# A guard against zero norms as a maximum over pairs, a later split of W1, and a new order behind the last scores

**Profile.** One profiled execution on the slowest core, in us unless ns is written; L12 is line 12 of the kernel. 1 busy time (PEld: TensorE's weight loads), 2 busy tenths in 40 slices (PEclk: granted clock), 3 DMA queues, 4 the chain that ended last, 5 costly groups with the idle time before them and its releaser, 6 DMA issues.

```text
span 1741.1 us, 89711 instructions
## 1 busy us (share of the span) xinstructions
PE 1578.5 (91%) x36892; PEld 1278.8 (73%) x36892; DVE 1380.0 (79%) x1952; ACT 1284.1 (74%) x2008; POOL 1070.1 (61%) x783
## 2 busy tenths in 40 slices
PE   7897688999999999999999999999999999999977
PEld 3575466777777778777777777777777787787765
DVE  5576776788888888887888888888878888888843
ACT  4794465678777788777788778788777787787853
POOL 2203565577766768667668676677766777667631
PEclk9898798999999999999999999999999999999988
DMA  3000123222324222323222332222342223232220
GB/s 121 2 0 13 42 63 92 66 67 52 85 68 114 65 52 68 88 69 100 59 71 68 78 102 67 70 68 54 85 109 70 64 52 88 68 75 67 49 69 26
DMA packets 75733, 116.84 MB, mean 67 GB/s; under 512 B 17294, under 2 KB 27276, under 8 KB 74764
## 3 DMA queue, kind: packets, MB, share of 16 engines
q1 hardware_dynamic: 75660, 115.99, 26.7%
HBM read 19.04 MB, written 1.05 MB: 12 GB/s over the span
## 4 chain that ended last, share of the span: by engine, by line
PE 76%; issue 10%; DVE 10%; ACT 3%; DVEq 1%; DMA 0%; POOL 0%; ACTq 0%; SPq 0%; POOLq 0%
PE ps L623 10%; PE ps L888 10%; PE ps L740 9%; PE ps L743 8%; PE ps L744 8%; PE ps L815 7%; DVE norm L1533 5%; PE ps L864 5%; PE ps L947 3%; PE ps L903 3%; PE ps L808 2%; PE ps L905 2%; PE ps L904 2%; DVE arena L1560 2%; PE ps L612 1%
## 5 line engine op out<-in xcount | busy, mean ns | idle before, releaser
L425 POOL TENSOR_TENSOR arena<-arena 128x1024 f32<-128x1024 f32 x192 | 456.2, 2376 | 136.3 <-DVE arena L1523 122.5
L434 POOL TENSOR_TENSOR arena<-arena,rnorm 128x1024 f32<-128x1024 f32 x192 | 361.6, 1905 | 232.2 <-ACT rnorm L1159 232.2
L623 PE MATMUL ps<-cst,arena 64*128 64x64 f32 x6656 | 291.0, 230 | 45.7 <-issue 13.9
L623 PEld LDWEIGHTS ps<-cst,arena 64*128 64x128 f32 x6656 | 249.3, 140 | 103.1 <-issue 89.3
L1148 ACT ACTIVATE arena<-ps 128x1024 f32<-128x1024 f32 x192 | 196.9, 1026 | 102.4 <-DVE arena L1523 101.3
L1519 DVE TENSOR_TENSOR arena<-ps,rope 128x1024 f32<-128x1024 f32 x192 | 233.8, 1218 | 32.6 <-PE ps L744 27.5
L1523 DVE TENSOR_TENSOR arena<-ps,rope 128x1024 f32<-128x1024 f32 x192 | 233.2, 1215 | 0.0
L743 PE MATMUL ps<-wqkv_lo,x_hi 128*128 128x512 f32 x576 | 231.0, 401 | 0.0
L744 PE MATMUL ps<-wqkv_hi,x_hi 128*128 128x512 f32 x576 | 230.7, 401 | 0.0
L1533 DVE TENSOR_REDUCE norm<-arena 128x16 f32<-128x1024 f32 x192 | 224.5, 1210 | 0.2 <-ACT arena L1148 0.2
L740 PE MATMUL ps<-wqkv_hi,x_lo 128*128 128x512 f32 x576 | 204.7, 437 | 0.6 <-issue 0.6
(11 more groups left out here) (120 smaller groups left out, 2805.3 us busy)
## 6 DMA issues: line engine op xcount, KB each, us to landing
v_sb<-v_nat SPq DMA_DIRECT2D x576, 130.0 KB
v_sb<-v_nat SPq DMA_DIRECT2D x192, 65.0 KB
wqkv_sb<-wqkv SPq DMA_DIRECT2D x6, 1536.0 KB, 6.5
v_sb<-v_sb SPq DMA_DIRECT2D x96, 65.0 KB
wo_sb<-wo SPq DMA_DIRECT2D x6, 512.0 KB, 3.9
w_sb<-w SPq DMA_DIRECT2D x6, 341.0 KB, 4.2
x<-xT SPq DMA_DIRECT2D x1, 1024.0 KB, 5.3
scl<-scales SPq DMA_DIRECT2D x6, 128.0 KB, 6.3
```

The lines of the kernel that those rows point to most:

```text
L425: pool.tensor_tensor(t_cos[:, m, j, :], t_cos[:, m, j, :], t_sin[:, j, :], ALU.add)\
L434: pool.tensor_tensor(x, x, rnorm[:, H * j:H * j + H].unsqueeze(2).to_broadcast([P, H, D]), ALU.mult).then_inc(s[done], 1)
L623: mm = pe.transpose(ps[0:width, bank + t, 64 * c:64 * c + 64], src[r], ident[r, r], tile_position=(64 * t, 0))
```

**Old kernel.**

| | before |
|---|---|
| median of 3 runs | 1737.72 us |
| the profiled execution's own time | 1742.95 us |
| its span in the profile | 1741.1 us |
| busy: TensorE / VectorE / ScalarE / GpSimd | 91% / 79% / 74% / 61% |
| granted TensorE clock, mean (1 is full) | 0.968 |
| chain that ended last: TensorE / VectorE / ScalarE | 76% / 10% / 3% |
| of it the sums of squares on VectorE, line 1533 | 5% |

**Computes.**

```python
def l2norm(t):
    return t / jnp.maximum(jnp.linalg.norm(t, axis=-1, keepdims=True), 1e-12)

def attn_layer(x, Wqkv, qs, ksc, Wo):
    q, k, v = (sh(t) for t in jnp.split(x @ Wqkv, 3, -1))
    q = l2norm(q) * qs
    k = l2norm(k) * ksc
    q = q * cos * scale + rotate_half(q) * sin * scale
    k = k * cos * inv + rotate_half(k) * sin * inv
    out = local_attention(q, k, v)          # windows of 32, softmax
    return out.transpose(0, 2, 1, 3).reshape(b, n, INNER) @ Wo

def ffn_layer(x, g, bln, W1, b1, W2, b2):
    mu = x.mean(-1, keepdims=True)
    var = ((x - mu) ** 2).mean(-1, keepdims=True)
    xn = (x - mu) / jnp.sqrt(var + 1e-05) * g + bln
    a, gate = jnp.split(xn @ W1 + b1, 2, -1)
    return a * jax.nn.gelu(gate, approximate=False) @ W2 + b2

for i in range(6):
    x = attn_layer(shift_tokens(x), ...) + x
    x = ffn_layer(shift_tokens(x), ...) + x
```

**Change tried.** The sums of squares are written into the even places of a tile of pairs, whose odd places hold 1e-24 from one memset at the start. The guard, until now a `tensor_scalar` in place, becomes a `tensor_reduce` with a maximum over each pair, into a tile of its own, and the wait for ScalarE's logarithm moves from the sums to the guard. GpSimd splits W1 as the last work of its slot. ScalarE squares the deviations of g - 2 ahead of a copy. Behind the last scores, the order on TensorE, ScalarE and VectorE is new with other banks; ScalarE loads the table of Gelu once, behind the last inverse deviation, instead of twice; and the last network's product goes to a tile of its own.

```diff
-LAST_BANKS = {SLOTS - 3: (0, 2, 3), SLOTS - 2: (5, 1, 0), SLOTS - 1: (2, 3, 6)}
+LAST_BANKS = {SLOTS - 3: (2, 3, 1), SLOTS - 2: (5, 4, 0), SLOTS - 1: (2, 3, 1)}
...
-        norm2 = sb("norm2", [P, 2 * H])
+        norm2 = sb("norm2", [P, 2 * H, 2])
+        normg = sb("normg", [P, 2 * H])
...
+        f_last = take(8192, 3, N)
...
@@ gpsimd, slot
                 if ahead:
-                    if after == 2:
-                        split_up(layer)
                     if more:
                         low(g + 2, 0)
                     if after == 6:
                         split_weights(layer, 1)
                     rotate(g + 1, 1, 1)
+                    if after == 2:
+                        split_up(layer)
...
@@ tensor, behind the last slot
             slot(g, ahead=False)
-            pe.wait_ge(s["o_normed"], CREDIT + 4 * g)
-            variance(g - 2, 0)
             pe.wait_ge(s["centred"], CREDIT + 4 * g + 3)
             attend(g, 0, 0, 6)
             pe.wait_ge(s["centred"], CREDIT + 4 * g + 4)
             attend(g, 0, 1, 2)
+            pe.wait_ge(s["o_copied"], CREDIT + 2 * g)
+            variance(g - 2, 5)
+            pe.wait_ge(s["o_normed"], CREDIT + 4 * g)
+            turn_p(g, 1, 0)
             project_out(g - 1)
-            pe.wait_ge(s["o_normed"], CREDIT + 4 * g + 1)
-            turn_p(g, 1, 6)
             turn_o(g, 0, 2)
-            down(g - LAG)
-            pe.wait_ge(s["att_done"], CREDIT + g)
-            attend(g, 1, 0, 4)
-            attend(g, 1, 1, 6)
-            pe.wait_ge(s["f_done"], CREDIT + g - 2)
-            mean(g - 1, 1)
+            attend(g, 1, 0, 6)
+            attend(g, 1, 1, 0)
             pe.wait_ge(s["f_log"], CREDIT + g - 1)
+            down(g - LAG, 5)
+            mean(g - 1, 4)
+            turn_o(g, 1, 6)
             pe.wait_ge(s["o_copied"], CREDIT + 2 * g + 1)
             last_up(g - 2)
-            turn_o(g, 1, 4)
-            variance(g - 1, 1)
-            project_out(g, 6)
+            variance(g - 1, 4)
+            project_out(g, 0)
+            mean(g, 6)
+            pe.wait_ge(s["f_done"], CREDIT + g - 2)
+            pe.wait_ge(s["f_log"], CREDIT + g)
+            pe.wait_ge(s["att_done"], CREDIT + g + 1)
+            last_up(g - 1)
+            variance(g, 6)
             down(g - 2, 7)
-            mean(g, 4)
-            variance(g, 4)
-            pe.wait_ge(s["f_log"], CREDIT + g)
-            last_up(g - 1)
-            pe.wait_ge(s["att_done"], CREDIT + g + 1)
             last_up(g)
             pe.wait_ge(s["f_done"], CREDIT + g - 1)
             down(g - 1, 7)
             pe.wait_ge(s["f_log"], CREDIT + g + 1)
-            down(g, 4)
+            down(g, 6, f_last)
...
@@ scalar, inverse_norms
-                act.activation(norml[:, :], norm2[:, :], ACT.Ln, scale=2.0 ** 24).then_inc(s["logged"], 1)
+                act.activation(norml[:, :], normg[:, :], ACT.Ln, scale=2.0 ** 24).then_inc(s["logged"], 1)
@@ scalar, slot
+                if norm:
+                    square(g - 2)
                 if att:
                     copy_o(g - 1, 1)
                 if ahead:
                     inverse_norms(g + 1, 0)
                 exps(g, 1, 0)
-                if norm:
-                    square(g - 2)
                 exps(g, 1, 1)
@@ scalar, behind the last slot
-            inverse_deviation(g - 2, 0)
-            copy_p(g, 1, 6)
+            copy_p(g, 1, 0)
+            inverse_deviation(g - 2, 5)
             shift(g - 1)
             copy_o(g, 0, 2)
             round_norm(g - 2)
-            act.preload_act_table_set("gelu_and_others")
-            last_gates(g - 2)
+            copy_o(g, 1, 6)
             square(g - 1)
-            act.preload_act_table_set("natural_log_exp_and_others")
-            copy_o(g, 1, 4)
-            inverse_deviation(g - 1, 1)
+            inverse_deviation(g - 1, 4)
             round_norm(g - 1)
             shift(g)
             square(g)
-            inverse_deviation(g, 4)
+            inverse_deviation(g, 6)
             act.preload_act_table_set("gelu_and_others")
+            last_gates(g - 2)
+            round_norm(g)
             last_gates(g - 1)
-            round_norm(g)
             last_gates(g)
...
@@ vector
+            dve.memset(norm2[:, :, :], 1e-24).then_inc(s["floored"], 1)
...
                 for j in range(2):
                     dve.wait_ge(s["squared"], CREDIT + 2 * n + 1 + j)
-                    dve.wait_ge(s["logged"], CREDIT + n)
-                    dve.tensor_reduce(norm2[:, H * j:H * j + H], sq[:, j, :].rearrange("p (h d) -> p h d", h=H),
+                    dve.wait_ge(s["guarded"], CREDIT + n)
+                    dve.tensor_reduce(norm2[:, H * j:H * j + H, 0], sq[:, j, :].rearrange("p (h d) -> p h d", h=H),
                                       AX.X, ALU.add).then_inc(s["normed"], 1)
                 dve.wait_ge(s["normed"], CREDIT + 2 * n + 2)
-                dve.tensor_scalar(norm2[:, :], norm2[:, :], 1e-24, None, ALU.max).then_inc(s["guarded"], 1)
+                dve.wait_ge(s["logged"], CREDIT + n)
+                dve.tensor_reduce(normg[:, :], norm2[:, :, :], AX.X, ALU.max).then_inc(s["guarded"], 1)
...
@@ vector, behind the last slot
             normalise(g, 0, 0, 6)
             normalise(g, 0, 1, 2)
             residual(g - 1)
-            add(g - LAG)
-            normalise(g, 1, 0, 4)
-            normalise(g, 1, 1, 6)
-            subtract_mean(g - 1, 1)
+            normalise(g, 1, 0, 6)
+            normalise(g, 1, 1, 0)
+            add(g - LAG, 5)
+            subtract_mean(g - 1, 4)
             for b in range(B - LAG):
                 final(b)
+            residual(g, 0)
+            subtract_mean(g, 6)
             last(g - 2)
-            residual(g, 6)
             add(g - 2, 7)
-            subtract_mean(g, 4)
             final(B - 3)
             last(g - 1)
+            last(g, f_last)
             add(g - 1, 7)
             final(B - 2)
-            last(g)
-            add(g, 4)
+            add(g, 6)
             final(B - 1)
```

More of the change, by code:

```diff
@@ L224, in build @@
         w_high wq_ready wk_ready wv_ready rope_even rope_odd x_high x_split q_proj k_proj v_proj squared roped
-        normed guarded logged inverted rope_added q_scaled k_scaled q_turned k_turned q_copied k_copied v_copied v_moved
+        floored normed guarded logged inverted rope_added q_scaled k_scaled q_turned k_turned q_copied k_copied v_copied v_moved
         scored maxed centred exped p_turned p_copied attended recip o_normed
@@ L940, in last_up, with down @@
                 up(ps[:, c, N:2 * N], 0, 1).then_inc(s["f_value_up"], 2)
-            def down(f, bank=1):
+            def down(f, bank=1, gated=f_a):
                 pe.wait_ge(s["f_prod"], CREDIT + 3 * f + 3)
@@ L946, in down @@
                     size = HT[i][1]
-                    mm = pe.matmul(ps[:, bank, 0:N], w2_sb[0:size, i, :], f_a[0:size, i, :],
+                    mm = pe.matmul(ps[:, bank, 0:N], w2_sb[0:size, i, :], gated[0:size, i, :],
                                    start=(i == 0), stop=(i == 2))
@@ L1575, in subtract_mean, with product @@
                 dve.tensor_tensor(f_c, f_x, ps[:, bank, 0:N], ALU.subtract).then_inc(s["f_centred"], 1)
-            def product(f, i, value, count):
+            def product(f, i, value, count, gated=f_a):
                 size = HT[i][1]
-                dve.wait_ge(s["f_down"], CREDIT + f)
+                if gated is f_a:
+                    dve.wait_ge(s["f_down"], CREDIT + f)
                 dve.wait_ge(s["p_h_loaded"], 16 * layer_of(f) + 16)
@@ L1583, in product @@
                 dve.wait_ge(s["f_value_up"], CREDIT + 2 * f + count)
-                dve.scalar_tensor_tensor(f_a[0:size, i, :], value[0:size], par[0:size, L_BA + i:L_BA + i + 1],
+                dve.scalar_tensor_tensor(gated[0:size, i, :], value[0:size], par[0:size, L_BA + i:L_BA + i + 1],
                                          f_g[0:size, i, :], ALU.add, ALU.mult).then_inc(s["f_prod"], 1)
@@ L1637, in _ @@
             rope_products(0, 0, 1)
+            dve.wait_ge(s["floored"], 1)
             norms(0, 0)
@@ L1652, in _, with last @@
             slot(g, ahead=False)
-            def last(f):
+            def last(f, gated=f_a):
                 a, b, c = LAST_BANKS[f]
-                product(f, 2, ps[:, a, N:2 * N], 2)
-                product(f, 0, ps[:, c, 0:N], 2)
-                product(f, 1, ps[:, c, N:2 * N], 2)
+                product(f, 2, ps[:, a, N:2 * N], 2, gated)
+                product(f, 0, ps[:, c, 0:N], 2, gated)
+                product(f, 1, ps[:, c, N:2 * N], 2, gated)
             normalise(g, 0, 0, 6)
```

**Predicted.** The prediction took TensorE with one hole per slot as the bound. Guard 47 to 57 us, split 2, squares nothing and end 5 summed to 54 to 64 us; it took 57, predicting 1681 us, range 1667 to 1702 us.

**Outcome.** The edit saved 3.1% of the run time.

The changed kernel takes 1683.52 us, the median of 4 runs (1680.68 to 1690.8), against 1737.64 us (1737.53 to 1738.82): a ratio of 0.9693 with a 95% interval of 0.9663 to 0.9724, or 54 us less. The profiled execution took 1680.68 us, with a span of 1678.7 us. The profiled execution of before lies 5.3 us above that median, so the two spans, 62.4 us apart, overstate the difference.

The account below looks back on a forecast made before the run.

Parts of the forecast that it names:

- The main cause: End of a slot: VectorE's guard delays the normalised output for which TensorE waits with the second scores; 47 to 57 us.
- That the guard was held: End of a slot: the 32-element guard took 2.18 us, read as held until GpSimd's rotation was done.
- The cost of the reduction: Guard as a reduction of 64: about 0.2 us by the reductions' slope and not held, freeing 1.9 us of VectorE.
- What TensorE gets back: Before the second scores: only TensorE's wait of 1.26 us, in some 37 to 45 slots, 47 to 57 us.
- The split of W1: In six slots: splitting last takes 1.65 us of GpSimd out from ahead of a rotation; 2 us gained.
- The squares ahead of the copy: On ScalarE: squaring the deviations ahead of the copy fills idle time; nothing gained.
- Behind the last scores: At the end: last output projection some 6 us sooner, part given back by gates after one table load; 5 us net.
- The other side: Reduction held by GpSimd like the guard, split delaying the scaling 1.65 us in six slots: about 1747 us; slower: 0.03.

**Why the prediction was right.**

The forecast was 57 us less, and 54.1 us less was measured. The forecast was added up from 47 to 57 us for the guard, 2 us for the split of W1 and 5 us for the end; the guard alone brought 49 us, the split nothing, and the end some 3 to 5 us by the traces.

**The main cause.** The guard against zero norms, one small VectorE instruction, was held by GpSimd, and TensorE waited behind it in 38 of the 43 slots from 4 to 46, 42.6 us in all. Written as a reduction over pairs it is not held. With the new guard alone in the old kernel, the time fell from 1736.5 to 1687.3 us; with the old instruction alone put back into the changed kernel it rose to 1734.4 us. The prediction named this cause and this path.

**That the guard was held.** This was read from one instruction: 2.18 us for 32 elements, starting inside GpSimd's rotation and ending 0.04 us after it. All 46 guards of over 0.5 us in the kernel before end 0.03 to 0.04 us after a GpSimd instruction. The Trainium skill ("SBUF — State Buffer", section "Who interferes with whom") says that a `tensor_scalar` can run in a mode that takes the ports shared with GpSimd, and is then blocked until a GpSimd instruction that has them already is done, whereas a `tensor_reduce` on this chip never contends. The traces agree: 46 of 96 held in the one form, none of 96 in the other, although 53 of these began inside a GpSimd instruction. They show the hold and its end, not the port.

**The cost of the reduction.** The estimate, about 0.2 us for 64 elements from the slope between 512 and 1,024, measured 0.220 us.

**What TensorE gets back.** The prediction did not count the 1.9 us that VectorE saves but the 1.26 us that TensorE waited. That was the right quantity: an ordinary slot fell by 1.3 to 1.4 us, the wait and some 0.1 us of shorter busy time, and then TensorE's own work filled the slot, with TensorE 97.5% busy. The count was a little high. It took 37 to 45 slots at 1.26 us, 47 to 57 us; in slots 4 to 46 the trace has 33 waits of 40.1 us and five of 2.5 us. At the end of five slots the guard was 0.6 us long, and at the end of five more, those with the split of W1, 0.26 us. In the profiled executions the new guard alone brought 44.3 us in slots 4 to 46 and 3.5 us behind them.

**The split of W1.** Here a step failed: "2 us" for moving 1.65 us of GpSimd from ahead of a rotation. With the split put back the kernel took 1684.7 us against 1683.5 us, and the slots were the same. In four of the slots behind a split (11, 19, 27 and 35) TensorE waits some 2 us for ScalarE, which can hide a later rotation. But slot 43, also behind a split, has no such wait, and it too took the same time with the late split as with the early one (30.01 and 30.04 us). So the rotation was not what TensorE waited for there; the forecast gave no row for the 2 us. With the old guard the late split even cost a little: it let the rotation meet the guard at the end of five more slots, and behind one of these, in slot 43, TensorE waited 1.2 us for VectorE. Slots 4 to 46 took 3.4 us longer than before in that trace. Most of the rest lies in slots 11 and 35, whose lengths differ by 1.3 and 2.1 us over the six kernels, and cannot be put down to the split.

**The squares ahead of the copy.** Forecast as nothing. With the squares put back, the ordinary slots stayed within 0.1 us of 30.0 us. The median was 4.7 us higher, 1688.3 us, in runs that overlap those of the changed kernel.

**Behind the last scores.** Forecast: the last projection 6 us sooner, 5 us net. In the profiled executions the projection came 6.4 us sooner against the last score maximum, and nothing was given back: the last addition too came 6.4 us sooner. Gates after a single table load did not cost the end anything. But part of the 6.4 us goes with the granted clock, 0.79 before and 0.94 after between the maximum and the projection. With the new guard and the old order this stretch took 22.2 us at 0.92, with the new order and the old form of guard 19.0 us at 0.91, with both new 16.9 us at 0.94. So at a like clock the order is worth some 3 to 5 us, at or a little below the forecast, and that the two executions show 6.4 us is in part luck. The medians do not separate it: with the new guard alone the kernel took 1687.3 us, and the three kernels with the new guard and the new order took 1683.5, 1684.7 and 1688.3 us.

**The other side.** A reduction held like the guard, for 1747 us, did not occur; no new guard took more than 0.222 us in any of the runs.

**What to carry to other kernels.**

Look at minimum, median and maximum of a small instruction, not only at its mean: 180, 277 and 2182 ns for the same 32 elements say that something else sets its time, and the instruction that ends at the same moment on another engine says what. If VectorE and GpSimd work side by side, write a small guard on the critical path in a form that is not held (here a reduction over pairs), even if it costs more by itself (220 against 180 ns here), and count as its gain only what the waiting engine gets back. Moving work on GpSimd can change a VectorE instruction that shares no data with it.

**What the runs showed of the hardware that was not expected.**

- The reduction's time did not vary: 219 to 222 ns in 384 guards of four kernels, with 53 of 96 begun inside a GpSimd instruction in each.
- Writing out of place did not free the `tensor_scalar`: 180 to 2187 ns, as in place.
- In slots 11, 19, 27 and 35, each behind one with the split of W1, ScalarE idles about 3 us before its first copy (in slot 11 3.00 us in the changed kernel, 3.26 us with the split put back), for nothing that the profile shows. ScalarE's outer loop turns back there. These slots take 31.6 to 34.2 us in all six kernels, and TensorE's wait there is the longest left in the loop. Its cause was not tried.
- The granted clock differed between executions in the short stretch behind the last scores, from the last score maximum to the last projection: 0.74 to 0.96 in the six traces. A few us there cannot be put down to an order of work without comparing the clocks.
